# Keys scaled on VectorE, a re-planned first turn, unrolled loops and centred value weights in an RWKV and feed-forward kernel

**Trace summary.** How to read it: one execution, slowest core, us unless ns; L and a number is a source line. 1 busy time by engine, 2 the same in 40 slices (tenths; PEclk the granted TensorE clock), 3 DMA queues, 4 the chain that set the end, 5 groups by cost and what they waited for, 6 DMA issues and landing times.

```text
span 239.8 us, 4212 instructions
## 1 busy us (share of the span) xinstructions
PE 222.6 (93%) x1420; PEld 186.6 (78%) x1420; DVE 161.0 (67%) x398; ACT 90.3 (38%) x193; POOL 105.8 (44%) x106
## 2 busy tenths in 40 slices
PE   6999979999988999999999999999999798999992
PEld 4668657487757998967779989767799798868991
DVE  2289799538463996469858985679569947346333
ACT  2137820221746325112774343115763341112510
POOL 3090265694943475228404763256136725012441
PEclk9999995799999999999999999999999999999999
DMA  6906800000020000000210000000200000000101
GB/s 174 371 1 174 329 3 1 0 3 0 0 89 2 3 0 4 0 3 0 80 51 0 0 0 0 0 0 2 85 0 4 0 4 0 0 0 3 44 3 45
DMA packets 4928, 8.85 MB, mean 37 GB/s; under 512 B 592, under 2 KB 3248, under 8 KB 4528
## 3 DMA queue, kind: packets, MB, share of 16 engines
q1 hardware_dynamic: 4496, 8.39, 10.2%
q10 hardware_dynamic: 416, 0.25, 0.4%
HBM read 7.60 MB, written 1.05 MB: 36 GB/s over the span
## 4 chain that ended last, share of the span: by engine, by line
PE 35%; issue 27%; DVE 21%; POOL 9%; ACT 4%; DMA 2%; DVEq 1%; POOLq 1%; ACTq 0%
PE bank L1207 6%; DVE wdec L713 5%; PE bank L1056 5%; DVE A L721 5%; ACT A L516 3%; PE bank L1099 3%; PE bank L1174 3%; PE bank L1218 3%; POOL h_lo L400 2%; DVE rq L708 2%; DVE h L858 2%; PE bank L1193 2%; DMA xT<-xT_dram 2%; PE bank L1128 2%; PE bank L1158 1%
## 5 line engine op out<-in xcount | busy, mean ns | idle before, releaser
L373 POOL TENSOR_TENSOR kq<-kq,wdec 128x256 f32<-128x256 f32 x28 | 23.5, 840 | 51.4 <-PE bank L1099 51.4
L1099 PE MATMUL bank<-rq,kq 128*128 128x128 f32 x224 | 33.8, 296 | 3.0 <-DVE rq L708 2.4
L1099 PEld LDWEIGHTS bank<-rq,kq 128*128 128x128 f32 x224 | 29.2, 201 | 8.6 <-DVE rq L708 5.1
L400 POOL TENSOR_TENSOR h_lo<-h,h_hi 128x256 fp32r<-128x256 f32 x32 | 28.7, 900 | 14.2 <-ACT h_hi L577 14.2
L562 ACT ACTIVATE sg<-bank,wsu 128x256 f32<-128x256 f32 x32 | 15.1, 473 | 32.4 <-PE bank L1207 32.3
L708 DVE TENSOR_TENSOR rq<-rq,wdec 128x512 f32<-128x512 f32 x28 | 24.1, 862 | 2.7 <-PE bank L1099 1.8
L858 DVE SCALAR_TENSOR_TENSOR h<-bank,wsu,sg 128x256 f32<-128x256 f32 x32 | 15.3, 478 | 11.8 <-ACT sg L562 11.6
L681 DVE SCALAR_TENSOR_TENSOR mixed<-bank,vec,xx 128x256 f32<-128x256 f32 x40 | 17.3, 475 | 7.8 <-PE bank L1028 6.9
L1207 PE MATMUL bank<-xh_hi,wu_lo 128*128 128x256 f32 x64 | 20.4, 319 | 1.1 <-DVE h L858 0.8
L713 DVE TENSOR_TENSOR wdec<-wdec 128x256 f32<-128x256 f32 (+6 forms) x28 | 18.0, 644 | 3.4 <-ACT A L516 3.4
L1218 PE MATMUL bank<-wd_hi,h_lo 128*128 128x256 f32 x64 | 19.3, 302 | 0.0
(11 more groups left out here) (143 smaller groups left out, 528.0 us busy)
## 6 DMA issues: line engine op xcount, KB each, us to landing
wdownT<-wdown_dram SPq DMA_DIRECT2D x1, 1024.0 KB, 7.1
wup<-wup_dram SPq DMA_DIRECT2D x1, 1024.0 KB, 7.4
wgate<-wgate_dram SPq DMA_DIRECT2D x1, 1024.0 KB, 9.8
xtok<-xtok_dram SPq DMA_DIRECT2D x4, 256.0 KB, 3.2
xT<-xT_dram SPq DMA_DIRECT2D x3, 257.0 KB, 3.5
out_dram<-outs SPq DMA_DIRECT2D x3, 256.0 KB, 2.2
const<-const_dram SPq DMA_DIRECT2D x1, 417.0 KB, 7.6
xT<-xT_dram SPq DMA_DIRECT2D x1, 256.0 KB, 3.9
```

What stands on the lines that cost most here:

```text
L373: nc.gpsimd.tensor_tensor(kk, kk, ww, ALU.mult).then_inc(k_scaled, 1)
L400: nc.gpsimd.tensor_tensor(hs[1][:, it], h[:, it % HB], hs[0][:, it].bitcast(F32), ALU.subtract).then_inc(hl_ready, 1)
L1099: last = nc.tensor.matmul(bank[LEVEL_BANK[n % 2]][:, a * Q:(a + 1) * Q].rearrange("p (e b l) -> p e b l", e=2, l=Ln), kq[:, c, j * Q:(j + ...
```

**Old kernel.**

| what | value |
|---|---|
| time, median of 3 runs | 241.72 us |
| profiled execution, own time | 241.57 us |
| its span | 239.8 us |
| TensorE busy | 222.6 us (93%) |
| VectorE busy | 161.0 us (67%) |
| ScalarE busy | 90.3 us (38%) |
| GpSimd busy | 105.8 us (44%) |
| first matmul of the levels of turn 0 | 23.3 us |
| rotation of x that opens turn 1, and that of turn 2 | 72.85, 122.89 us |
| keys scaled on GpSimd, 28 times | 23.5 us busy |
| queries scaled on VectorE, 28 times | 24.1 us busy |

**Reference program.**

```python
xx = shifted - hidden
z = tanh((hidden + xx * time_maa_x) @ w1).reshape(.., 5, 32)
mix = einsum('btfd,fdc->fbtc', z, w2)                 # mw, mk, mv, mr, mg
xw = hidden + xx * (time_maa_w + mw)                  # and xk, xv, xr, xg
r = xr @ W_r.T; k = xk @ W_k.T; v = xv @ W_v.T; g = silu(xg @ W_g.T)
w = exp(-exp(tanh(xw @ decay_w1) @ decay_w2 + time_decay))
# for every token, for each head:
out_t = r_t @ (u * k_t v_t + S); S = k_t v_t + w_t * S
out = (out - mean(out)) * rsqrt(var(out) + EPS)       # over the 64 channels of a head
out = (out * gamma + beta) * g
x = layernorm(x + out @ W_o.T)
h = silu(rot(x) @ W_gate.T * ..) * (rot(x) @ W_up.T * ..)
x = layernorm(x + rot(h) @ W_down.T * ..)
```

**Patch.** Four things are changed together. The keys are scaled on VectorE, right after the queries of the same level. In turn 0 the projections of keys and values, both decay products and the mix of `g` for group 1 stand beside the levels, where only the four other mixes and the first decay product stood; the third part of the down weights is scaled at level 6 and the fourth where the third was. The three loops over the middle turns are written out. The value weights are centred within each head ahead of use, so that every head's output has mean zero: the group norm then squares on ScalarE, sums on VectorE, and needs no `bn_stats` and no subtraction of a mean.

```diff
-            def scale_k(g, n):
...
-                nc.gpsimd.tensor_tensor(kk, kk, ww, ALU.mult).then_inc(k_scaled, 1)
...
             def turn(g, first=False, last=False):
                 for n in range(7):
-                    scale_k(g, n)
-                    if first and 2 <= n <= 5:
-                        mix_add(1, n - 2)
+                    if first and n >= 2:
+                        for i in ((0,), (1,), (2, 3), (4,), ())[n - 2]:
+                            mix_add(1, i)
...
                 if first:
-                    mix_add(1, 4)
+                    pool.wait_ge(og_ready, 1)
                     split_low(wg, wgate, whi_ready, 2, wg_lo_ready)
...
-            with pool.Fori(1, G - 1) as g:
+            for g in range(1, G - 1):
                 turn(g)
...
+            def square(g):
+                act.wait_ge(o_psum, 2 * g + 2)
+                wait_last(act, gsum_done, g)
+                nc.scalar.activation(sq[:], heads_out, ACT.Square).then_inc(sq_ready, 1)
...
                 nc.vector.tensor_tensor(qq, qq, ww, ALU.mult).then_inc(q_scaled, 1)
+                if n > 0:
+                    dve.wait_ge(k_scaled, 7 * g + n)
+                kk = kq[:].rearrange("p c (b e l) -> p (c b) e l", e=2, l=Ln)[:, :, 0]
+                kw = wdec[n][:].rearrange("p c (b e) -> p (c b) e", e=2)[:, :, 1:2].to_broadcast([P, CH * nb, Ln])
+                nc.vector.tensor_tensor(kk, kk, kw, ALU.mult).then_inc(k_scaled, 1)
...
+            def centre_v():
+
+                dve.wait_ge(L["W_v"], 16)
+                wv = proj["v"][:].rearrange("p c (h n) -> p (c h) n", n=HS)
+                nc.vector.tensor_reduce(vsum[:], wv, AXIS.X, ALU.add).then_inc(vsum_done, 1)
+                dve.wait_ge(vsum_done, 1)
+                nc.vector.scalar_tensor_tensor(
+                    wv, vsum[:].rearrange("p (a n) -> p a n", n=1).to_broadcast([P, CH * HEADS, HS]), -1.0 / HS, wv,
+                    ALU.mult, ALU.add).then_inc(wv_centred, 1)
...
             def group_norm(g):
-                dve.wait_ge(o_psum, 2 * g + 2)
-                for j in range(J):
-                    for hh in range(HEADS):
-                        last = nc.vector.bn_stats(gstat[:, j * HEADS + hh],
-                                                  bank[OUT_BANK][:, j * C + hh * HS:j * C + (hh + 1) * HS])
-                last.then_inc(gstat_done, 1)
-                dve.wait_ge(gstat_done, g + 1)
+                dve.wait_ge(sq_ready, g + 1)
+                wait_last(dve, gvar_ready, g)
+                nc.vector.tensor_reduce(gsum[:], sq[:], AXIS.X, ALU.add).then_inc(gsum_done, 1)
+                dve.wait_ge(gsum_done, g + 1)
                 wait_last(dve, grs_ready, g)
-                moments(g, gstat, gm, HS, GN_EPS, gmv_done, gvar_ready)
...
+                nc.vector.tensor_scalar(gvar[:], gsum[:], 1.0 / HS, GN_EPS, ALU.mult, ALU.add).then_inc(gvar_ready, 1)
...
                     if first:
-                        if 1 <= n <= 4:
-                            mix(1, n - 1)
-                        if n in DOWN_AT:
-                            scale_down(DOWN_AT.index(n))
+                        if n == 1:
+                            scale_down(0)
+                            mix(1, 0)
+                        elif n == 2:
+                            mix(1, 1)
+                            mix(1, 2)
+                        elif n == 3:
+                            mix(1, 3)
+                            scale_down(1)
+                        elif n == 4:
+                            mix(1, 4)
+                        elif n == 6:
+                            scale_down(2)
...
             for i in range(5):
                 mix(0, i)
+                if i == 1:
+                    centre_v()
...
+            def beside_level(n):
+
+                if n == 0:
+                    z(1)
+                    rotate_down(0)
+                elif n == 1:
+                    mix_tiled(1)
+                elif n == 2:
+                    mix_gate(1)
+                    rotate_down(1)
+                elif n == 3:
+                    dec1(1)
+                elif n == 4:
+                    channels(1, "k", k_psum)
+                elif n == 5:
+                    dec2(1)
+                    rotate_down(2)
+                else:
+                    v(1)
...
                 if first:
-                    rotate_down(2)
+                    rotate_down(3)
                     chunk(0, 1, first)
-                    channels(1, "k", k_psum)
-                    dec2(1)
-                    mix(1, 4, early=True)
+                    channels(1, "r", r_psum)
+                    channels(1, "g", g_psum)
+                    keep_warm(1, b=STATE_BANK[0])
                     norm_transpose(0)
-                    channels(1, "r", r_psum)
                     loaded("W_o")
+                    keep_warm(3, b=STATE_BANK[0])
                     w_o(0, add_x=True)
-                    v(1)
-                    rotate_down(3)
-                    channels(1, "g", g_psum)
+                    keep_warm(6, b=STATE_BANK[0])
                     y_transpose(1, first=True)
```

More of the change, by code:

```diff
@@ L27 @@
 ALU = mybir.AluOpType
+AXIS = mybir.AxisListType
 T = 1024
@@ L80 @@
 KT_BANK = 1
+KT_BANK_0 = 6
 OUT_BANK = 2
@@ L87 @@
 FFN_BANK = 7
-DOWN_AT = [0, 5]
 HB = 4
@@ L95, in mix_bank, with kT_bank @@
 def mix_bank(g, n):
-    early = isinstance(g, int) and g <= 1
-    return V_MIX_BANK if n == "v" and not early else MIX_BANK[n]
+    return V_MIX_BANK if n == "v" and g > 1 else MIX_BANK[n]
+def kT_bank(g):
+    return KT_BANK if g else KT_BANK_0
 def wait_last(eng, sem, value):
-    if not isinstance(value, int) or value > 0:
+    if value > 0:
         eng.wait_ge(sem, value)
@@ L157, in build @@
         S = sb("S", [P, CH, P])
-        gstat = sb("gstat", [P, J * HEADS, 6])
-        gm = moment_tiles("gm", J * HEADS)
+        vsum = sb("vsum", [P, CH * HEADS])
+        sq = sb("sq", [P, J * HEADS, HS])
+        gsum = sb("gsum", [P, J * HEADS])
+        gvar = sb("gvar", [P, J * HEADS])
         grs = sb("grs", [P, J * HEADS])
@@ L272, in build @@
         xx_done = sem("xx_done")
-        gstat_done = sem("gstat_done")
-        gmv_done = sem("gmv_done")
-        centred = sem("centred")
+        vsum_done = sem("vsum_done")
+        wv_centred = sem("wv_centred")
+        sq_ready = sem("sq_ready")
+        gsum_done = sem("gsum_done")
         stat1_done = sem("stat1_done")
@@ L293, in halves @@
             return bank[b][:, :].rearrange("p (c t) -> p c t", c=2)
+        heads_out = bank[OUT_BANK][:].rearrange("p (a n) -> p a n", n=HS)
         block = ctx.enter_context(nc.Block())
@@ L327, in _ @@
             load_xT(2)
-            with sp.Fori(1, G - 2) as g:
+            for g in range(1, G - 2):
                 load_xT(g + 2)
@@ L377, in group_rsqrt @@
                 wait_last(pool, norm_ready, g)
-                nc.gpsimd.tensor_tensor(grs[:], gm["var"][:], neghalf[:], ALU.pow).then_inc(grs_ready, 1)
+                nc.gpsimd.tensor_tensor(grs[:], gvar[:], neghalf[:], ALU.pow).then_inc(grs_ready, 1)
             def rsqrt1(g):
@@ L410, in turn @@
                 if first:
+                    pool.wait_ge(wprod, 7)
                     split_low(wu, wup, whi_ready, 1, wu_lo_ready)
@@ L470, in k_out, with decay_exp @@
                 nc.scalar.copy(kq[:], halves(PROJ_BANK["k"])).then_inc(k_ready, 1)
-            def decay(g):
+            def decay_exp(g):
                 act.wait_ge(dec2_psum, g + 1)
@@ L478, in decay @@
                 last.then_inc(exp_ready, 1)
+            def decay(g):
                 act.wait_ge(exp_ready, g + 1)
@@ L533, in kT_out @@
                 wait_last(act, st_psum, 2 * g)
-                nc.scalar.copy(kT[:], bank[KT_BANK][:].rearrange("p (j c n) -> p j c n", j=J, c=CH)).then_inc(kT_ready, 1)
+                nc.scalar.copy(kT[:], bank[kT_bank(g)][:].rearrange("p (j c n) -> p j c n", j=J, c=CH)).then_inc(kT_ready, 1)
+            def square(g):
+                act.wait_ge(o_psum, 2 * g + 2)
+                wait_last(act, gsum_done, g)
+                nc.scalar.activation(sq[:], heads_out, ACT.Square).then_inc(sq_ready, 1)
             def affine(g):
@@ L592, in turn @@
                     split_high("wup", wu, wup)
+                    decay_tanh(1)
                     split_high("wgate", wg, wgate)
+                    decay_exp(1)
                     rectangles(0, 5)
                     rectangles(0, 6)
+                    kT_out(0)
+                    wd_high(2, 0, IT // 2)
+                    k_out(1)
+                    decay(1)
+                    square(0)
+                    r_out(1)
+                    v_out(1)
+                    affine(0)
+                    g_out(1)
+                    wd_high(4, IT // 2, IT)
+                    y_signed(1)
                 elif last:
@@ L603, in turn @@
                     silus(g, 5, 6)
+                    kT_out(g)
```

(89 more changed lines are left out.)

3 lines of the change are left out of this document (removed).

**After the run.** Run time went up by 1.8%.

The kernel after takes 246.05 us (median of four runs, 245.69 to 246.84) against 241.8 us; the ratio is 1.0181 with a 95% interval of 1.0138 to 1.0225. It is slower by 4.3 us, which the interval shows clear of noise. All ratios here leave out disturbed executions, which the medians hold, so a ratio is not quite the quotient of two medians. The profiled execution took 246.33 us with a span of 244.5 us (before: 241.57 and 239.8).

The account below looks back on a forecast made before the run. TensorE, packed, and VectorE, almost never idle, were taken to share the limit in the levels of turns 1 to 3. 241.7 + 1.5 - 1 + 1 - 3.5 - 2.1 = 237.6, stated as 238.3 us for possible overlap; range 233.5 to 243.

Parts of the forecast that it names:

- together -3.5 us: After turn 0's levels: low down weights no longer hold the rotation (1.86 us) or transpose (about 0.9), group norm 0.7 shorter.
- a gain of 1 us: Turn 0's levels: about 4.5 us more VectorE work fits idle time and stretched instructions, 24.30 us becoming 23.
- About +0.5 us in each of three turns: Levels of turns 1 to 3: key scaling costs VectorE about 0.4 us a level, net 0 to 0.2 after credit.
- The credit that I gave for h_lo: Levels of turns 1 to 3: h_lo starts 0.6 us sooner, falls on the masked copy, stretches query scaling and decay product less.
- the query scaling's 0.97 us: Levels of turns 1 to 3: query scaling's time before, claimed stretched by h_lo running beside it.
- Centring costs 1 us.: Ahead of turn 0's levels: centring the value weights costs 1 us.
- The shorter group norm gives 0.7 us more in each of turns 1 to 3: Turns 1 to 3: the shorter group norm saves about 0.7 us each, 2.1 us in the sum.
- the loops give nothing: Middle turns: writing out the loops gives nothing visible in the profile.
- The rival that I named,: Levels 1 to 6, all four turns: key scaling wholly on the path, 24 times 0.4 us, about 244 us; slower by over 0.5%: 0.21.

**Why the prediction was wrong.**

The forecast was 238.3 us (233.5 to 243) and faster; the kernel takes 246.05 us. The main cause of the slowdown is TensorE's order behind the levels of turn 0 (the seven steps of the recurrence in the first group of tokens). The projections of r and g stand ahead of the transpose of the norm, and that of r waits for the second state update. The norm is ready at 61.55 us and transposed at 66.01. With the transpose put ahead of the projection of r (and ScalarE's affine step, which follows it, moved up too) the time fell from 246.05 to 243.29 us, level with the kernel before (ratio 1.0017, 0.9973 to 1.0061). Within the kernel that has its keys on GpSimd the same edit took it from 244.29 to 239.52 us. In both pairs of traces the stretch from the transpose of the keys to the rotation that opens turn 1 became 4.1 us shorter (26.46 to 22.33, and 26.42 to 22.32). Some 1.6 us of these come from a drop of the clock in the projection of r: in one trace with the same late order and the full clock the stretch took 24.78 us, which leaves 2.5 us for the order itself. With the second state update put ahead of the group norm, so that r waited less, the stretch shortened by 2.7 us, but the kernel took 246.39 us, no less than the change; in its trace the levels began 2.2 us later and took 1.8 us longer, which stays open. The second cause is the keys on VectorE, 2.8 us in the turns 1 to 3: putting them back took 246.05 to 244.29 us with the late transpose, and 243.29 to 239.52 without it. Neither edit alone made the kernel faster than before (ratios 1.0097 and 1.0017); both together did (239.52 us, 0.9854).

Step by step:

- **Behind the levels of turn 0, "together -3.5 us".** This is the step that failed most: it measured +1.28 us. The parts that it was added up from came true. The shorter group norm has its result 4.0 us after the last output matmul ends, instead of some 4.6; the wait of the rotation for the low down weights is gone; from the norm's transpose to the rotation it takes 11.71 us instead of 14.14. But I followed the chain of data, norm to transpose, and not TensorE's program order. Two projections that had stood behind the norm's transpose now stood between the norm's end and the transpose. With the transpose put ahead of r the stretch took 22.33 us, 2.85 less than before the change. The diff showed it: `channels(1, "r")` and `channels(1, "g")` ahead of `norm_transpose(0)`, and `wait_last(pe, S_ready, 2 * g)` in the projection of r, which VectorE fulfils only behind the group norm's sum.
- **The levels of turn 0, "a gain of 1 us".** They grew by 2.39 us, from 24.39 to 26.78. I added busy times against idle time, as if the work could fill any gap; VectorE's idle time in the levels grew from 4.1 to 5.1 us. The sum also had no term for TensorE, which has 123 matmul records there instead of 94. A level's matmul waits for the scaled keys of the level before, and VectorE's queue puts mixes between; twice a key scaling ran beside a sum on GpSimd and took 1.32 and 1.31 us instead of 0.41. Ahead of the fifth level TensorE idled 2.33 us, and it then ran at a lower clock. A lower clock alone does not explain the growth, since its mean over the levels was 0.79 before and 0.94 after. With the keys back on GpSimd the levels take 24.83 us at the full clock and 26.42 at 0.94. On the kernel before, the keys alone added 0.69 us. So how the 2.39 us divide between the keys, the place of the drop and TensorE's added work is not settled.
- **"About +0.5 us in each of three turns" for the keys.** The mechanism was right in part and the size too small. The keys cost 0.85, 0.87 and 1.06 us, 2.8 in all, where I said 1.5; moved alone onto VectorE in the kernel before, they cost 2.3. A level's step in turn 1 is 2.64 us with the keys on VectorE and 2.46 us without. The credit that I gave for h_lo (the remainder that GpSimd forms in each level) did not come: the decay product became shorter (0.71 to 0.18 us), but h_lo now stands in the way of the query scaling, which still takes 1.06 us. I had also put the query scaling's 0.97 us before down to h_lo; it ended 0.55 us behind the key scaling on GpSimd, and h_lo began only 0.04 us before that one's end.
- **"Centring costs 1 us."** The levels start at 24.48 instead of 23.28 us, 1.2 us later, behind 0.68 and 1.36 us of new work on VectorE. No run left the centring out, so that this work is the whole reason is not shown.
- **"The shorter group norm gives 0.7 us more in each of turns 1 to 3", and the loops give nothing.** With the keys back on GpSimd turns 1 and 2 take 49.04 and 48.97 us against 50.04 and 49.98 before, and turn 3 takes 40.24 against 41.08: 1.0, 1.0 and 0.84. The sum for the two together was a little small. Of the 1.0 us of turn 1, 0.5 lies between the transpose of the keys and that of the norm (13.99 us instead of 14.52). Another 0.3 lies ahead of it, in the levels, where a step fell from 2.55 to 2.46 us and the group norm has no part; the loops may be the reason, but no run took them alone.
- **The rival that I named,** the keys whole on the path of the levels (24 times 0.4 us) with 244 us, did not happen as described: the turns 1 and 2 lost 0.85 and 0.87 us to the keys, and not 2.4 each. Its time was also summed too low, as 24 times 0.4 us in place of the 1.5 us of my own sum gives 245.7 and not 244. That the measured 246.05 us lies near is luck.

This kernel's time depends on when the clock drops in turn 0. The same kernel, the one with the keys back, took 240.3 us at a mean clock of 1.00 and 246.0 at 0.97 to 0.98. In twelve more runs it took 242.71 to 248.27 us. So a comparison of medians carries some us of luck. Runs at nearly one mean clock, 0.984 to 0.986, give 240.46 to 241.3 us for the kernel before and 245.69 and 246.33 for the change. With the keys put back alone they give 243.83 to 244.15, and with the transpose ahead of r alone two gave 243.3 and one 245.65. That fits a cost of some 2 us for the keys and some 2.7 for the order, though the mean does not say where a drop fell. The cost of the keys, 1.8 us by one pair of medians and 3.8 by the other, is best read from the turns 1 to 3, where the traces repeat to 0.02 us.

**What to carry to other kernels.**

When the order of calls on an in-order engine is changed, list for each new neighbour what it waits for, and ask when the result that stands behind it is ready: here a projection that itself waited 2.3 us held a transpose that the whole turn waited for. Moving work from an engine that is half idle to one that paces a loop costs the moved work less what it frees (here 0.41 us of key scaling made a level's step 0.18 us longer, 2.64 against 2.46), and contention between two engines can move to the next instruction instead of going away. A busy share that falls (GpSimd by 29.5 us, VectorE by 4.9) says nothing of the time.

**What the runs showed of the hardware.**

- A VectorE instruction of two elements per partition took 1.69 us, where ones of its size and kind just behind it took 0.15. Its inputs lie in SBUF, and it ran beside a GpSimd subtraction; it ended with it, at 73.0 us, as it did in the kernel before (1.23 us, ending at 65.7), while the statistics read from PSUM just ahead took their usual 0.76 us. Timeline of the kernel after:

```profile
68.47 4.53 POOL L390 TENSOR_TENSOR wg_lo<-wgate,wg_hi 128x2048 fp32r<-128x2048 f32 x1 [7.64 <-DVE og L801]
...
70.53 0.76 DVE L815 BATCH_NORM_STATS2 stat<-bank 128x6 f32<-128x256 f32 x2 [2.14 <-PE bank L1172]
71.33 1.69 DVE L759 TENSOR_TENSOR m_diff<-stat 128x2 f32<-128x2 f32 x1
72.94 0.15 DVE L760 TENSOR_TENSOR m_m<-stat 128x2 f32<-128x2 f32 x1
```

- After 2.3 us of idle time TensorE's projection of r ran at the lower of its two levels, 1.2 GHz, for most of its length in two traces with the late order (3.41 and 3.60 us instead of 1.89; a mean of 0.68 over the two projections in the kernel after). In the first trace with the keys put back the same gap of 2.33 us stood ahead of it, and it kept 2.4 GHz (1.97 us). The same gap does not always bring a drop. The projections at 6.2 to 7.2 us, in code that no edit touched, took 1.10 us in seven traces and 2.04 us in one, where the profile shows a granted clock of 1.00 all the same; the cause is open.
